# Layer 1 of a four-layer kernel: the line's interpolation and the clips change engine, GpSimd's passes wait for VectorE's tile, and xin has two buffers

### Which function is being tuned?

```python
def _deform(x, w_off):
    off = _conv(x, w_off, 1).reshape(B * C, H * W, 2)
    coords = off + grid
    rows = jnp.clip(coords[..., 0], 0, H - 1)
    cols = jnp.clip(coords[..., 1], 0, W - 1)
    r0, r1, c0, c1 = floor(rows), ceil(rows), floor(cols), ceil(cols)
    fr, fc = rows - r0, cols - c0
    vals_t = fr * (v_rt - v_lt) + v_lt
    vals_b = fr * (v_rb - v_lb) + v_lb
    return fc * (vals_b - vals_t) + vals_t
...
x = x + (_conv(_deform(_gn(x), w_off), w_conv, 1) + b_conv)
```

### Which lines change?

The three line passes go from GpSimd to VectorE (`down`); GpSimd's corner passes of a tile wait in addition for `tile_done` of the tile in front; the clips go from VectorE to ScalarE, as Relu (for the upper edge, a negated Relu and a negation); `split` no longer waits for the clips; `xin` has two buffers, and the first two fetches of a pair are issued before its tiles.

```diff
-    xin = carve(CH)
+    xin = carve(2 * CH).rearrange("p (s f) -> p s f", s=2)
...
+        XIN, ST = (xin0, xin1), (st0, st1)
...
+            def fetch(p, q):
+                m = p * TILES + q
+                if m > 1:
+                    pool.wait_ge(added, m - 1)
+                for k in range(2):
+                    pool.dma_start(xin[k * HP:(k + 1) * HP, q % 2].rearrange("p (j f) -> p j f", j=2),
+                                   x1r[p, k][:, MIX[q]]).then_inc(XIN[q % 2], 16)
+
...
...
             for p in range(PAIRS):
+                for q in range(2):
+                    fetch(p, q)
                 for t in range(TILES):
                     n, s = p * TILES + t, t % 3
                     size_x = maps[:, s, COL].rearrange("p (h w) -> p h w", w=W)
-                    here = XT[:, s, 1:1 + RO, 1:1 + W]
-                    corner, across, line = D[:, s, CORNER], D[:, s, ACROSS_Y], D[:, s, ACROSS_X]
+                    corner, across = D[:, s, CORNER], D[:, s, ACROSS_Y]
                     pool.wait_ge(picked, n + 1)
+                    if t:
+                        pool.wait_ge(tile_done, n)
                     nc.gpsimd.tensor_tensor(corner, corner, across, ALU.subtract)
-                    nc.gpsimd.tensor_tensor(line, line, here, ALU.subtract)
                     pool.drain()
                     pool.wait_ge(sized, n + 1)
                     nc.gpsimd.tensor_tensor(corner, corner, size_x, ALU.mult)
-                    nc.gpsimd.tensor_tensor(line, line, size_x, ALU.mult)
                     pool.drain()
                     nc.gpsimd.tensor_tensor(corner, corner, across, ALU.add)
-                    nc.gpsimd.tensor_tensor(line, line, here, ALU.add)
                     pool.drain().then_inc(u_ready, 1)
-                for q, r in enumerate(MIX):
-                    m = p * TILES + q
-                    if m:
-                        pool.wait_ge(added, m)
-                    for k in range(2):
-                        pool.dma_start(xin[k * HP:(k + 1) * HP].rearrange("p (j f) -> p j f", j=2),
-                                       x1r[p, k][:, r]).then_inc(xread, 16)
+                for q in range(2, TILES):
+                    fetch(p, q)
 
...
             def finish(p, t):
 
                 s = t % 3
-                ty, tx = views(s)
                 dve.wait_ge(offsets_in, p * TILES + (t + 1))
-                nc.vector.tensor_scalar(tx[:, :, 0:1], tx[:, :, 0:1], 0.0, None, ALU.max)
-                nc.vector.tensor_scalar(tx[:, :, W - 1:W], tx[:, :, W - 1:W], 0.0, None, ALU.min)
-                if t == 0:
-                    nc.vector.tensor_scalar(ty[0:HP, 0:1], ty[0:HP, 0:1], 0.0, None, ALU.max)
-                if t == LAST:
-                    nc.vector.tensor_scalar(ty[HP:P, RO - 1:RO], ty[HP:P, RO - 1:RO], 0.0, None, ALU.min)
-                dve.drain().then_inc(clipped, 1)
                 nc.vector.tensor_reduce(ext, maps[:, s].rearrange("p m f -> p (m f)"), AX.X, ALU.max,
                                         apply_absolute_value=True).then_inc(ext_out, 1)
 
...
@@ -695,6 +690,14 @@
 
                 s = t % 3
                 line, other = D[:, s, ACROSS_X], D[:, s, CORNER]
+                here = XT[:, s, 1:1 + RO, 1:1 + W]
+                dve.wait_ge(sized, p * TILES + (t + 1))
+                nc.vector.tensor_tensor(line, line, here, ALU.subtract)
+                dve.drain()
+                nc.vector.tensor_tensor(line, line, views(s)[1], ALU.mult)
+                dve.drain()
+                nc.vector.tensor_tensor(line, line, here, ALU.add)
+                dve.drain()
                 dve.wait_ge(u_ready, p * TILES + (t + 1))
                 nc.vector.tensor_tensor(other, other, line, ALU.subtract)
                 dve.drain()
...
                 for q in range(TILES):
                     out = y[:, q % 2]
                     dve.wait_ge(y_in, p * TILES + (q + 1))
-                    dve.wait_ge(xread, p * (32 * TILES) + 32 * (q + 1))
-                    nc.vector.tensor_tensor(out, out, xin, ALU.add)
+                    dve.wait_ge(XIN[q % 2], p * (16 * TILES) + 32 * (q // 2 + 1))
+                    nc.vector.tensor_tensor(out, out, xin[:, q % 2], ALU.add)
                     dve.drain().then_inc(added, 1)
                     for j in range(2):
                         nc.vector.bn_stats(halves[:, bass.ds(p * ENTRIES + (2 * q + j) * 6, 6)], out[:, j * BANK:(j + 1) * BANK])
...
                     last.then_inc(evicted, 1)
+                ty, tx = (maps[:, t % 3, m].rearrange("p (h w) -> p h w", w=W) for m in (ROW, COL))
+                act.drain()
+                lower = [tx[:, :, 0:1]] + [ty[0:HP, 0:1]] * (t == 0)
+                upper = [tx[:, :, W - 1:W]] + [ty[HP:P, RO - 1:RO]] * (t == LAST)
+                for edge in lower:
+                    nc.scalar.activation(edge, edge, ACT.Relu)
+                for edge in upper:
+                    nc.scalar.activation(edge, edge, ACT.Relu, scale=-1.0)
+                act.drain()
+                for edge in upper:
+                    nc.scalar.activation(edge, edge, ACT.Identity, scale=-1.0)
                 act.drain().then_inc(offsets_in, 1)
 
...
             def split(p, t):
                 n, s = p * TILES + t, t % 3
-                act.wait_ge(clipped, n + 1)
+                if n:
+                    act.wait_ge(picked, n)
                 nc.scalar.activation(positive[:, COL], maps[:, s, COL], ACT.Relu)
                 nc.scalar.activation(positive[:, ROW], maps[:, s, ROW], ACT.Relu).then_inc(signed, 1)
                 act.drain()
```

More of the change, by code:

```diff
@@ L39 @@
 PARTS = 4
-ARENA = 52400
+ARENA = 52700
 def flat(x):
@@ L554, in layer1 @@
         imgs = [held.enter_context(nc.semaphore(f"l1_img{c}")) for c in range(PARTS)]
-        (scaled, wts, zeroed, normed, conved, evicted, offsets_in, clipped, ext_out, far_ready, signed, sized, copied, picked,
-         u_ready, tile_done, y_in, added, summed, std_in, std_ready, xread, st0, st1) = (
+        (scaled, wts, zeroed, normed, conved, evicted, offsets_in, ext_out, far_ready, signed, sized, copied, picked,
+         u_ready, tile_done, y_in, added, summed, std_in, std_ready, xin0, xin1, st0, st1) = (
             held.enter_context(nc.semaphore("l1_" + n)) for n in (
-                "scaled", "wts", "zero", "norm", "conv", "evicted", "offs", "clip", "ext", "far", "signed", "sized", "copied",
-                "picked", "u", "tile", "y", "added", "sum", "stdin", "std", "xin", "st0", "st1"))
+                "scaled", "wts", "zero", "norm", "conv", "evicted", "offs", "ext", "far", "signed", "sized", "copied",
+                "picked", "u", "tile", "y", "added", "sum", "stdin", "std", "x0", "x1", "st0", "st1"))
         block = held.enter_context(nc.Block())
-        ST = (st0, st1)
+        XIN, ST = (xin0, xin1), (st0, st1)
         N_WTS = 16 * (3 * NB + NB + 1)
```

### What does the profiler show before the change?

One profiled execution on the slowest core, in us unless ns is written; L12 is line 12 of the kernel. 1 busy time (PEld: TensorE's weight loads), 2 busy tenths in 40 slices (PEclk: granted clock), 3 DMA queues, 4 the chain that ended last, 5 costly groups with the idle time before them and its releaser, 6 DMA issues. The chain is left out here.

```text
span 5523.1 us, 78027 instructions
## 1 busy us (share of the span) xinstructions
PE 4260.3 (77%) x28232; PEld 1661.1 (30%) x28232; DVE 3744.2 (68%) x3299; ACT 2063.9 (37%) x1594; POOL 3067.9 (56%) x1380
## 2 busy tenths in 40 slices
PE   2789956777767699463798888898789889999870
PEld 0233312222222488342222222232222222222220
DVE  8262448484848321684598888898759888889872
ACT  0111143444444244000454444545344445454432
POOL 1000036272726111784587877888658788888870
PEclk9899978888888899786899999999889999999985
DMA  1050331414140455565587888888778788888779
GB/s 71 1 183 1 116 66 31 93 26 99 19 105 1 123 152 148 179 216 178 134 210 194 207 204 197 201 204 202 187 173 207 191 201 204 200 204 202 195 183 354
DMA packets 336522, 836.87 MB, mean 152 GB/s; under 512 B 94856, under 2 KB 127880, under 8 KB 322824
## 3 DMA queue, kind: packets, MB, share of 16 engines
q1 hardware_dynamic: 271240, 672.59, 48.2%
q10 hardware_dynamic: 48256, 92.85, 6.1%
q0 software_dynamic: 16640, 67.12, 4.3%
HBM read 658.17 MB, written 131.60 MB: 143 GB/s over the span
## 5 line engine op out<-in xcount | busy, mean ns | idle before, releaser
L1389 POOL TENSOR_TENSOR arena<-arena 128x1024 f32<-128x1024 f32 x864 | 1904.5, 2231 | 510.5 <-DVEq L1491 389.1
L157 PE MATMUL psum<-arena 64*64 64x512 f32 x11520 | 1312.4, 614 | 540.6 <-ACTq L815 190.3
L1565 ACT ACTIVATE arena<-arena 128x3072 f32 (+1 forms) x288 | 798.1, 2771 | 1225.9 <-PE psum L1688 1020.8
L1688 PE MATMUL psum<-arena 64*64 64x512 f32 x9216 | 1146.6, 623 | 105.1 <-POOL arena L1389 98.0
L1481 DVE COPY_PREDICATED arena<-psum,arena 128x3072 f32<-128x3072 uint8 x288 | 1067.1, 3705 | 0.0
L157 PEld LDWEIGHTS psum<-arena 64*64 64x64 f32 x11520 | 459.1, 138 | 1393.0 <-issue 1034.8
L1488 DVE COPY_PREDICATED arena<-psum,arena 128x2048 f32<-128x2048 uint8 x288 | 723.1, 2511 | 110.9 <-issue 90.3
L1662 PE MATMUL psum<-arena 128*109 (+1 forms) x1152 | 568.7, 626 | 91.0 <-ACT arena L1637 83.8
L1669 PE MATMUL psum<-arena 36*128 36x512 f32 x1152 | 596.6, 639 | 44.3 <-POOLq L1379 22.3
L1688 PEld LDWEIGHTS psum<-arena 64*64 64x64 f32 x9216 | 323.2, 137 | 896.8 <-issue 895.6
L1521 DVE TENSOR_TENSOR arena<-arena,psum 128x1024 f32<-128x1024 f32 x288 | 351.5, 1220 | 37.3 <-PE psum L1669 4.4
(11 more groups left out here) (147 smaller groups left out, 4121.0 us busy)
## 6 DMA issues: line engine op xcount, KB each, us to landing
arena<-corners SPq DMA_DIRECT2D x3456, 128.0 KB, 3.8
arena<-x SPq DMA_DIRECT2D x48, 1024.0 KB, 15.8
x<-arena ACTq DMA_DIRECT2D x128, 256.0 KB, 4.2
hartley<-arena POOLq DMA_DIRECT2D x64, 512.0 KB, 4.5
arena<-hartley SPq DMA_DIRECT2D x32, 1024.0 KB, 7.8
arena<-arena ACTq DMA_DIRECT2D x192, 144.0 KB
arena<-in_x SPq DMA_DIRECT2D x8, 2048.0 KB, 9.2
arena<-in_x SPq DMA_DIRECT2D x32, 512.0 KB, 4.0
```

The costliest lines, as they stand in the source:

```text
L157: last = nc.tensor.matmul(out(i, j), weights(i, j, t), source(i, j, t // 3, t % 3), start=(t == 0), stop=(t == K - 1), tile_position=(i * ...
L1389: nc.gpsimd.tensor_tensor(d[:, q], d[:, q], tap[:, m], ALU.mult).then_inc(prod, 1)
L1565: nc.scalar.activation(Dv[:, s, XYP:UP + 1, :, 0:W], shifted(1, ((PW, 3), (PW, RO), (1, W))), ACT.Identity)
L1688: last = nc.tensor.matmul(mixed[e * HP:(e + 1) * HP, p], wd[rows, k], Dv[rows, k % 3, q, e * (RO // 2):(e + 1) * (RO // 2), 0:W], start=st ...
```

### What were the times without the change?

| what | us |
|---|---|
| kernel, median of 3 | 5517.88 |
| profiled execution, its own time | 5525.14 |
| its span in the trace | 5523.1 |
| window 700 to 1860, around layer 1: TensorE busy | 808.8 |
| the same: VectorE, GpSimd, ScalarE busy | 727.6, 555.1, 496.1 |
| the same: granted TensorE clock, share of full speed | 0.84 |
| evictions of the offsets (L762) in 700 to 1830: ScalarE idle before them | 222.5, of it 118.5 until VectorE's L704, 75.3 until TensorE |
| TensorE in 700 to 1830: idle before matmuls | 364.4, of it 190.3 until ScalarE's L815, 108.4 until L762 |
| VectorE's add of xin (L735): idle before it | 137.9 until the xin DMA, 41.6 until ScalarE's L814 |

### What did the forecast say?

The prediction took VectorE together with GpSimd to bound the kernel. Its terms, 105 us off the tile loops, 30 us off the pair ends and 4 us added by the clips, made -131 us: 5,387 us, range 5,350 to 5,430.

### Faster or slower?

The edit saved 2.3% of the run time.

The changed kernel takes 5386.34 us (median of 4, 5376.81 to 5390.93) against 5515.02 us for the kernel before in the same comparison (median of 4); the ratio is 0.9768, with a 95% interval of 0.9746 to 0.9791. That is 128.7 us less. The span of the profiled execution is 5382.1 us.

The account below looks back on a forecast made before the run.

Parts of the forecast that it names:

- Step 1: Layer 1's tile loop: VectorE together with GpSimd bounds it, GpSimd's first pass coming every 23.8 us on average.
- Step 2: One tile of layer 1 after the change: about 18.6 us, 19.1 us with an occasional slow branch.
- Step 3: Layer 1's tile loops: 4.1 to 4.7 us saved in each of six tiles, 4 pairs, about 105 us.
- Step 4: Pair ends: 9 us saved in three pairs, 3 in the last, 30 us; ScalarE's clips at pair heads cost 4 us.
- The other side: Tile loop: GpSimd drifts into VectorE's six passes, tile about 31 us, kernel about 5,690 us; slower given 0.03.

### Why was the prediction right in its total and its main mechanism, and wrong in the sizes of two terms?

**The main cause.** The kernel is 128.7 us faster mainly because, but for a pair's last tile, GpSimd no longer runs beside VectorE's passes of 128x1024. Such a pass has both inputs in SBUF and takes 1.23 us with GpSimd quiet and 3.2 us beside one of GpSimd's. Before, VectorE's clips and its three passes beside GpSimd took 12.4 us of a tile (2.5 and 9.9); now its six quiet passes take 7.7 us. The loops over the tiles lost 117.6 us, of 131.7 us that layer 1 lost in the trace; the other 14.1 us lie at the ends of the pairs of images, where the input to be added is fetched earlier. The line that does this is the one wait for VectorE's tile in front. With that wait alone added to the kernel before, it took 5392.1 us against 5510.8 us, ratio 0.9793; with the whole change except the wait it took 5480.2 us, ratio 0.9948; with the whole change the ratio is 0.9768. Moving the line passes to VectorE, the one part that looks like the substance of the change, is not needed for the gain: both ways an ordinary tile in the second half of a pair takes 18.2 us, once bound by VectorE alone, once by GpSimd's six passes and VectorE's three in turn.

The Trainium skill tells the same mechanism: its page "SBUF — State Buffer", section "Who interferes with whom", says that a VectorE instruction with two SBUF inputs contends with a GpSimd instruction that reads SBUF, and that `tensor_reduce` never does on this chip. The trace agrees with both: the pass with two SBUF inputs goes from 1.23 to 3.2 us, while the reduce takes 2.29 us in either state. The predicated copies, whose mask lies in PSUM, stay at 1.3 us beside GpSimd. That page of the Trainium skill speaks of an exclusive lock. The trace comes near that and does not reach it: in the kernel before, VectorE got through three passes in 9.9 us (1109.30 to 1119.20) while GpSimd got through about three, and one after the other they take 3.9 + 7.3 = 11.2 us. So 1 to 2 us of work did overlap, by this estimate, and not more.

**Step 1, the bound.** The prediction said that VectorE together with GpSimd bounds the tile loop. That held. Before, the time from one tile to the next was 22.8 to 25.3 us for most of them; after, it is 18.2 to 18.5 us, with two of 20.2 to 20.7 us in each pair, and VectorE waits for no other engine in it.

**Step 2, the tile of 18.6 us, 19.1 with a slow branch (a longer idle gap of VectorE behind its branch).** It added the check, copies and reduce, 10.4 us, and six quiet passes, 7.8 us, which makes 18.2 us; the 0.4 us on top came from no row. Measured: 7.7 us for the passes and 18.2 to 18.5 us for an ordinary tile; with the two slow branches of each pair the six intervals behind a pair's first are 19.0 us on average. The sum by durations of single rows held because all of them were taken with the neighbour in the state that it would have.

**Step 3, 105 us from the tile loops: too small.** The loops lost 117.6 us. The prediction gave 4.1 to 4.7 us to each of 24 intervals, six in each pair. Those 24 lost 4.6 us each (23.6 to 19.0 us), 111.0 us together. The first interval of each pair, to which it gave nothing, lost 1.7 us, 6.6 us in four pairs; with the clips alone put back on VectorE it takes 15 us again, as before, so this is the clips' part. The 4.1 to 4.7 us do not follow from its own figures either: 23.8 us less 18.6 to 19.1 us is 4.7 to 5.2 us. The last tile's own end was forecast to gain nothing; it took 1.3 us more from its copies to VectorE's last pass.

**Step 4, 30 us from the ends of the pairs, less 4 for the clips: too large.** The ends gave 14.1 us: 21.0 us in the three pairs with a load behind them, where 27 were counted, 0.5 us in the last pair, where 3 were counted, and 7.4 us lost at the heads of the next pairs, where 4 were counted. In the three pairs VectorE's first add came 8.3 to 8.8 us sooner, but ScalarE's restart, and TensorE's behind it, only 6.7 to 7.6 us: the store took 22 to 23 us to land, under the load of the next image, where it had taken 21 us. The head of the next pair grew by 2.3 to 2.7 us and not by 1. About 0.9 us of that are ScalarE's clips ahead of its copies; 1.7 us are idle time of VectorE around the first branch, which nobody forecast (3.26 us from the start of the check's reduce to the start of the small copy, in place of 1.54). And in the last pair, without an image load, the add had waited only 1.0 us for its input, so there was little to gain. That the early fetch does pay was shown by a run of the changed kernel that issued the first two fetches of a pair only after its tiles: the stretch between two pairs grew by 9.3 us.

**The other side.** The strongest way to slower was that GpSimd drifts into all six of VectorE's passes, 31 us per tile. With the wait it met them only in the last tile of a pair, where two of the six took 3.2 us. Without the wait GpSimd met only two of the six, and the tile took 22.3 us.

That the total, 131 us, lay so close to the trace's 131.7 us within layer 1 was luck: steps 3 and 4 erred by 13 and 12 us in opposite directions. The rest of the span, nearly all of it other layers with the same code, differs by more than either error between the six traces (4435.4 to 4467.1 us), so spans alone would have shown neither.

### What carries over to other kernels?

Before moving work between VectorE and GpSimd, look at which of their instructions slow each other: compare the same instruction's duration with the neighbour busy and quiet. If passes of one kind grow from 1.2 to 3.2 us, order the two engines so that GpSimd runs beside VectorE's instructions that keep their time (here predicated copies and a reduce), with one semaphore wait; try that wait by itself before any work is moved. And take a stage's gain from cuts at the same instruction in both traces: the rest of a 5.4 ms program varied here by 32 us.

### What did the runs show of the hardware beyond that?

A very small instruction of VectorE can wait out a whole pass of GpSimd's: the clip of 128x8 takes 0.17 us alone, and 2.3 us when a pass of GpSimd's has just begun; before the change it took 1.92 us on average. The profile counts that time as busy.

Behind VectorE's branch on a register, the same code idles about 1.0 us in most tiles and 3.0 to 3.4 us at two fixed tiles of each pair, before and after the change, but nowhere in the changed kernel with the clips back on VectorE (55.1 us of such gaps became 32.1). The gap goes with the build and not with the data. The Trainium skill's page "Runtime: NRT & Kernel Launch", section "Instruction fetch mechanics", says that a taken branch to a target outside the fetched pages stalls for a fetch; that would fit fixed places that move with the code's layout, but no run here isolated it.
